# Graph attention on one core: VectorE reads TensorE's sums and logits late in its body, and the old sums are handed over one body later

### What is the reference?

```python
def _gat_layer(h_in, W, a_s, a_d, b, src, dst, n):
    h = (h_in @ W).reshape(n, Hh, Cc)
    alpha_s = jnp.sum(h * a_s, axis=-1)
    alpha_d = jnp.sum(h * a_d, axis=-1)
    e = jax.nn.leaky_relu(alpha_s[src] + alpha_d[dst], 0.2)
    m = jax.ops.segment_max(e, dst, num_segments=n)
    ex = jnp.exp(e - m[dst])
    alpha = ex / jax.ops.segment_sum(ex, dst, num_segments=n)[dst]
    out = jax.ops.segment_sum(h[src] * alpha[:, :, None], dst, num_segments=n)
    return out.reshape(n, Hh * Cc) + b
...
h = jnp.maximum(_layernorm(x, axis=-1), 0.0)
# edges get one self loop for each node
h = gelu(_gat_layer(h, W0, a_src0, a_dst0, b0, src, dst, n))
h = gelu(_gat_layer(h, W1, a_src1, a_dst1, b1, src, dst, n))
return x + h
```

### Which lines change?

Three bodies are put in another order. On VectorE, `node_shares` (reads the sums in PSUM) moves from the first place to behind `scan_partitions`; `logits_of_edges` (reads the logits in PSUM) and `node_totals` move behind it; `one_hots_of_edges` moves ahead of the logits. On ScalarE, `shares` moves behind `weigh_last`. On TensorE, the old sums are handed over in the body in which their receiver is `finished`, not `weighed`, and parts 1 and 2 of the sums move one place down each. No instruction is added or removed.

```diff
             def act_body(stored_, finished, weighed, landed, known_):
-                if finished:
-                    shares(finished)
                 if weighed:
                     exponentials(weighed)
                 if stored_:
                     move_actT(stored_)
                 if weighed:
                     weigh_last(weighed)
+                if finished:
+                    shares(finished)
                 if stored_:
                     store(stored_)
...
             def dve_body(stored_, finished, weighed, landed, known_):
-                if finished:
-                    node_shares(finished)
+
                 if weighed:
                     falls(weighed)
                 if landed:
                     take_values(landed)
                     scan_runs(landed)
                     run_maxima(landed)
-                    logits_of_edges(landed)
-                if finished:
-                    node_totals(finished)
                 if weighed:
                     for nth in range(DVE_PARTS):
                         weigh(weighed, nth)
                 if landed:
                     scan_partitions(landed)
                 if finished:
+                    node_shares(finished)
+                if landed:
+                    one_hots_of_edges(landed)
+                    logits_of_edges(landed)
+                if finished:
+                    node_totals(finished)
                     node_means(finished)
                 if known_:
                     one_hots_of_nodes(known_)
                     logit_parts(known_)
-                if landed:
-                    one_hots_of_edges(landed)
                 if finished:
                     residual(finished)
...
                 if landed:
                     ends_to_rows(landed)
+                if finished:
+                    hand_over(finished)
                 if weighed:
-                    hand_over(weighed)
                     sum_up(weighed, 0)
-                    sum_up(weighed, 1)
                 if stored_:
                     next_rows(stored_)
                 if weighed:
-                    sum_up(weighed, 2)
+                    sum_up(weighed, 1)
                 if landed:
                     carries_back(landed)
                 if weighed:
+                    sum_up(weighed, 2)
                     sum_up(weighed, 3)
                 if known_:
                     logits_to_edges(known_)
```

### What does the profiler show before the change?

The page is one execution under the profiler, slowest core; times in us unless marked ns, Lnnn a source line. Parts: engine busy times, 40 slices in busy tenths (PEclk is TensorE's granted clock), DMA queues, the critical chain, the costliest instruction groups (busy, mean ns, idle before and its releaser), DMA issues.

```text
span 4756.2 us, 55671 instructions
## 1 busy us (share of the span) xinstructions
PE 2772.6 (58%) x9786; PEld 1910.7 (40%) x9786; DVE 3545.8 (75%) x12391; ACT 2243.6 (47%) x7167; POOL 3047.0 (64%) x3188
## 2 busy tenths in 40 slices
PE   6556666666666666666645555555555555555555
PEld 5344444444444444444433333333333333333333
DVE  5577777777777777777756777777777777777777
ACT  4344444444444444444434444444444444444444
POOL 3366666666666666666636666666666666666664
PEclk9777777777777777777767777777777777777777
DMA  6444444444444444444434444445445555444453
GB/s 212 139 130 133 133 134 135 134 134 133 134 134 134 134 133 133 134 133 133 134 83 135 138 136 139 140 137 140 139 140 141 141 140 140 139 139 140 135 140 93
DMA packets 325448, 645.46 MB, mean 136 GB/s; under 512 B 97250, under 2 KB 194954, under 8 KB 325306
## 3 DMA queue, kind: packets, MB, share of 16 engines
q0 software_dynamic: 151008, 429.04, 33.3%
q1 hardware_dynamic: 128520, 171.76, 12.0%
q10 hardware_dynamic: 45890, 44.36, 2.7%
HBM read 597.18 MB, written 47.71 MB: 136 GB/s over the span
## 4 chain that ended last, share of the span: by engine, by line
POOL 52%; issue 24%; DMA 14%; PE 6%; DVE 3%; ACT 0%; POOLq 0%; SPq 0%; DVEq 0%; ACTq 0%
POOL rows_all L494 52%; DMA rows_all<-table,edge 13%; PE bank L1090 4%; PE bank L1040 1%; DMA table<-row 0%; PE bank L1098 0%; DVE stats L742 0%; DVE of_node L927 0%; DMA xg<-in_x_dram 0%; PE bank L1112 0%; DVE hnT L764 0%; DVE node_logit L925 0%; PE bank L1028 0%; POOLq L487 0%; DVE heir L954 0%
## 5 line engine op out<-in xcount | busy, mean ns | idle before, releaser
L494 POOL DMA_INDIRECT rows_all<-table,edge x3136 | 3007.1, 959 | 1656.8 <-issue 1057.1
L1090 PE MATMUL bank<-rows_all,onehot 128*128 128x264 f32 x6272 | 1928.1, 468 | 6.0 <-DVE rows_all L851 5.4
L1090 PEld LDWEIGHTS bank<-rows_all,onehot 128*128 128x128 f32 x6272 | 1431.9, 235 | 464.7 <-DVE rows_all L851 168.3
L1077 PE MATMUL bank<-ident,ahead 128*4 128x128 f32 x224 | 83.4, 372 | 1471.5 <-DVE behind L864 1471.5
L565 ACT ACTIVATE rows_all<-rows_all 128x64 f32<-128x64 f32 x3584 | 877.9, 337 | 3.7
L851 DVE TENSOR_TENSOR rows_all<-rows_all,bank 128x768 f32<-128x768 f32 (+1 forms) x672 | 658.4, 1035 | 0.0
L1077 PEld LDWEIGHTS bank<-ident,ahead 128*4 128x4 f32 x224 | 18.4, 82 | 1549.3 <-DVE behind L864 1549.3
L856 DVE COPY value<-rows_all 128x56 f32<-128x56 f32 x224 | 53.8, 240 | 772.9 <-DMA rows_all<-table,edge 772.9
L1098 PE MATMUL bank<-total,heir 128*128 128x264 f32 x448 | 278.1, 724 | 419.9 <-DVE heir L954 419.9
L603 ACT ACTIVATE row<-bank 128x264 f32<-128x264 f32 x112 | 43.7, 390 | 922.7 <-PE bank L1112 922.7
L871 DVE TENSOR_TENSOR onehot<-bank,dloc 128x1792 f32<-128x1792 f32 x224 | 453.5, 2024 | 7.7
(11 more groups left out here) (170 smaller groups left out, 3657.9 us busy)
## 6 DMA issues: line engine op xcount, KB each, us to landing
dst_b<-dst_row SPq DMA_DIRECT2D x224, 448.0 KB, 3.9
rows_all<-table,edge POOLq DMA_INDIRECT x3136
self_row<-table SPq DMA_DIRECT2D x224, 132.0 KB, 2.6
table<-row ACTq DMA_DIRECT2D x113, 132.0 KB
x_row<-in_x_dram SPq DMA_DIRECT2D x112, 128.0 KB, 2.1
out_dram<-y_out ACTq DMA_DIRECT2D x112, 128.0 KB
table<-row ACTq DMA_DIRECT2D x24, 528.0 KB, 3.8
xg<-in_x_dram SPq DMA_DIRECT2D x24, 512.0 KB, 3.6
```

Source lines behind the costliest of these rows:

```text
L494: nc.gpsimd.indirect_dma_start(out=G[u][:, j, :], out_offset=None, in_=table[L][0:N, :], in_offset=bass.IndirectOffsetOnAxis(ap=index[:, j ...
L1090: last = nc.tensor.matmul(bank[3 + t.half][:, 0:ROW], onehot[t.half][:, j, :], G[t.u][:, j, :], start=(j == 0), stop=(j == SLOTS - 1))
```

### How fast was the old version?

| | before |
|---|---|
| median of 3 runs | 4756.01 us (4749.59 to 4758.07) |
| the profiled execution: its own time, its span | 4758.0 us, 4756.2 us |
| TensorE busy | 2772.6 us (58%) |
| VectorE busy | 3545.8 us (75%) |
| ScalarE busy | 2243.6 us (47%) |
| GpSimd busy | 3047.0 us (64%) |
| DMA, mean over the span | 136 GB/s |
| chain that ended last, by engine | POOL 52%, issue 24%, DMA 14%, PE 6%, DVE 3% |

### What was expected?

The prediction took GpSimd to bound both layers. From 4756 us, -6 for the drains, +6 for layer one and -3 for layer two gave 4753 us, range 4733 to 4785.

### Did it help?

New time over old: 1.0041, so close to no change.

| | before | after |
|---|---|---|
| median (8 runs each, timed in turn) | 4752.35 us | 4772.47 us |
| lowest to highest | 4749.59 to 4758.07 | 4768.77 to 4782.77 |
| ratio to before, 95% interval | 1 | 1.0041 (1.0030 to 1.0052) |
| the profiled execution's span | 4756.2 us | 4772.0 us |

The change made the kernel 0.41% slower, by 20 us. The instructions are the same; so are the DMA's bytes. The two profiled executions lie 15.8 us apart, since that of the kernel before was 5.6 us above its median and that of the kernel after 1.3.

A forecast was written before the change was run, and what follows sets the result against it.

The forecast's parts named there:

- GpSimd as the bound: Both layers: GpSimd sets the pace; a layer-one body takes 19.85 us, 14 gathers at 1.25 us and one 2.6 us wait.
- the removed waits as slack: Steady state: losing VectorE's 1.4 us a body for TensorE, and TensorE's wait for old sums, gains nothing.
- The gain where no gathers run: In the two drains some bubbles go, 2 to 4 us each, about -6 us in all.
- the two drains: The two stretches where no gathers are left, about 37 us from the last gather to the end.
- The collision term: Gathers starting inside L829 take longer; its new place costs layer one +0.05 us a body, +6 us, layer two about -3 us.
- L829 now fills GpSimd's waiting gap in layer one and costs nothing: Layer one before the change: the one-hot at L829 runs while GpSimd waits, at no cost.
- The rival, that L829 covers a gather's start in every body of layer one: +0.3 us in 112 layer-one bodies, layer two as before, less 6 us: 4784 us; slower by over 0.2% had chance 0.32.

### Why was the prediction wrong?

**The main cause of the measured outcome.** The kernel went from 4752.35 to 4772.47 us, 0.41% slower, because GpSimd, which sets the pace, issues gathers (the indirect DMAs at L494, 14 in each loop body) that take longer than their usual 0.945 us, are held, when they begin inside certain VectorE instructions, and the new order moves such instructions onto the starts of gathers. The gathers' busy time rose by 28.2 us (3007.1 to 3035.3): 21.9 us in layer one and 6.3 in layer two. The computation of the carries (L887) held gathers for 1.2 us before and 15.5 after, the nodes' means (L958 to L966) for 2.6 and 22.4. With one input of three of these instructions (L887, L960, L966) moved from SBUF to PSUM, and the new order and nearly all durations kept, the kernel took 4744.0 us where the kernel before took 4760.76 on the same chip, a ratio of 0.9968 in place of 1.0041. The converse holds too: in the kernel before, reading one input of the 2.02 us one-hot (L871) from SBUF instead of PSUM made it 322 us slower in the one execution that was timed.

**GpSimd as the bound, and the removed waits as slack: right.** The prediction had a body of 19.85 us made of 14 gathers at 1.25 us and one 2.6 us wait. (As written that is 20.1 us: the 0.3 us between two gathers is counted a second time in the wait. 17.5 + 2.3 = 19.8 us fits.) VectorE's wait for TensorE, 57.7 us in 40 bodies, went away entirely and gave nothing back in the steady state: its wait for gathered rows rose from 111.5 to 171.8 us. GpSimd's waits for the first half of its own rows stayed (105.1 and 104.9 us in 40 bodies).

**The gain where no gathers run: right.** It was put at 6 us for the two drains, 2 to 4 us each. The stretch between the layers' gathers shrank by 7.4 us (49.8 to 42.4), that behind the last gather by 1.5 us (39.4 to 37.9): 8.9 us together, and neither of the two within its 2 to 4.

**The collision term: this is the step that failed.** The prediction said that "what can move the steady state is a collision", and priced layer one at +0.05 us a body, +6 us, and layer two at -3 us. Measured, layer one took 21.0 us more from its first gather to its last (2237.0 to 2258.0), 0.19 us in each of 112 bodies, and layer two 4.0 us more: +25 us where the two terms made +3. The mechanism was the right one, but it was tied to one instruction, the one-hot of the nodes (L829), because that was where the sample rows showed it. L829 did not cause the loss: it held gathers for 30.9 us before and 29.1 after, and in layer one its share even fell from 14.4 to 9.1 us. Its new place, 12.8 us behind the landing of the gathered rows (the copy at L856), was forecast well (12.7 measured). What was missed is every other instruction with two SBUF inputs that lay in the waiting gap and left it: L887, which moved from 6.85 to 4.66 us behind the landing, and L958 to L966, from 7.2 to 11.0. Their durations were in the same timeline, and the memory of their operands in the kernel.

**"L829 now fills GpSimd's waiting gap in layer one and costs nothing": wrong.** In layer one of the kernel before, 49 gathers were already held by it, for 14.4 us. The two rows that were read showed a body in which the gather began just as L829 ended.

**The rival, that L829 covers a gather's start in every body of layer one, +0.3 us each and 4784 us:** it had the right kind of cause and the wrong instruction, and at 4784 us it was 12 us above the measured time.

**What the Trainium skill says to this.** Its page "SBUF — State Buffer", section "Who interferes with whom", says: "A DVE instruction with two SBUF inputs contends with a GpSimd instruction that reads SBUF, not with one that only writes it". A gather of this kernel reads its row numbers from SBUF. The traces agree: with two SBUF inputs L871 held all 222 gathers that began inside it, by 1.5 us on average; with one input in PSUM it held none of 414. The same section has copies and `tensor_scalar` contend when they run in a mode that uses both ports, which fits L829; the traces show the holding but not the mode. By that rule the order that puts more such instructions on the starts of gathers is the slower one, as it was.

### What carries over to other kernels?

Where GpSimd issues indirect DMAs back to back, a VectorE instruction with two SBUF inputs is priced by where it begins against them, and one operand in PSUM takes it out of their way; here that cost nothing in its own duration (0.41 and 0.42 us). Measure the whole kernel all the same: when one instruction stops holding gathers, the gathers behind it move, and others may meet them. Before reordering such a VectorE body, list every instruction with both inputs in SBUF, and every wide `tensor_scalar` or copy, and mark which of them now sit in a gap of GpSimd's; a bubble that is taken off an engine with slack is worth nothing beside that. A sample row shows that a collision exists, but its price is only had by going through all gathers of a stretch.

### What did the runs show of the hardware?

- **A gather is held to the end of the instruction, less 0.12 us.** For the 222 gathers that began inside L871 with two SBUF inputs, the instruction's end minus the gather's start minus its overrun over 0.945 us was 0.12 us at the median (0.11 to 0.13), and the same 0.12 us for all 71 that L887 held in the kernel after. The longest overrun was 1.72 us. Where the next instruction holds too, the hold runs on: of the 113 gathers that L829 held in the kernel after, 65 were let go 0.12 us ahead of the end of the cast behind it (L836).
- **The one that comes first goes first, with the switch at 0.045 us.** In the kernel after none of the 45 gathers that began in the first 0.045 us of L887 was held; L887 itself then took 0.45 to 0.49 us in place of 0.41. Of the 78 that began later, 71 were held. Two bodies, GpSimd and VectorE:

```profile
1638.96 0.49 DVE L887 TENSOR_TENSOR carry<-runs,mark 4x256 f32<-4x256 f32 x1
1639.01 0.95 POOL L494 DMA_INDIRECT rows_all<-table,edge  x1 [0.30 <-issue]
...
1538.05 0.41 DVE L887 TENSOR_TENSOR carry<-runs,mark 4x256 f32<-4x256 f32 x1
1538.12 1.17 POOL L494 DMA_INDIRECT rows_all<-table,edge  x1 [0.30 <-issue]
```

- **Only the beginning of a gather is exposed.** In the kernel after, of the 938 gathers that began while VectorE ran nothing only the very first took over 1.0 us (1.04), whatever VectorE began while they ran. VectorE can pay instead: L829 took up to 0.88 us when it began while a gather ran, and at most 0.72 otherwise.
- **Instructions with one input in PSUM did not hold gathers.** Of the 467 that began inside L851 in the kernel after (1.04 us long, gathered rows times weights in PSUM) none took over 0.96 us.
- **A small shift may be enough.** Moving one operand (`runs`, read by L887) to PSUM in the kernel before put L829 0.08 us later in a body of 20 us, the gathers ran over by 10.1 us more, and the kernel was 0.17% (0.07% to 0.26%) slower. That the shift alone did it is not shown.
